# VectorE takes the third row sum into the first in four quarters, and two sum units a head go to TensorE one pair later

## The chip, the cores and the metric

One core of a Trainium2 chip runs the whole program. The metric is device time in microseconds (us) of that core, from one launch; the table below gives the median of three runs and the one execution that the hardware profiler recorded.

## The reference

A transformer block with adaptive layer norm, in float32. Input x is 2 x 2048 x 512. The parts that matter here:

```
h = layernorm(x) * (1 + ca) + sa
q, k, v = split(h @ Wqkv.T)                 # 2 batches x 16 heads, 32 numbers a head
attn = softmax(q @ k.T / sqrt(32))          # 32 heads of 2048 x 2048
x = x + ga * (attn @ v @ Wproj.T + bproj)
h = layernorm(x) * (1 + cb) + sb
x = x + gb * (fwht(silu(h @ W1.T) * (h @ W3.T)) @ W2.T)
```

The change concerns the divisor of the softmax, the sum of the exponentials over the keys for each query.

## The kernel before

The program runs in stages: weights are prepared, q, k and v are projected, then comes attention (`attend`), the output projection and the feed-forward part. Only attention changes. It goes over 32 heads (`HEADS`), and each engine has its own program with a `step(g)` for each head, so that the order of the work on an engine is the order in which the code issues it; the engines meet through semaphores.

A head has 64 numbers n: 16 key tiles of 128 keys times 4 stretches of 512 queries. For each n three things happen.

- TensorE computes a matmul for the row maxima of a head to come (line 892, `maximum`, into one of the four banks of `pmax`), and VectorE reduces that bank to 128 maxima (line 1071, `reduce`). The maxima run `EARLY` = 16 numbers ahead of the next head. The banks form a ring: a bank may be written again when VectorE has read what was in it four places before (`ring_free`).
- TensorE computes the scores of the head (line 937, `score`, three banks `pexp`), with the maxima already in the contraction, and ScalarE takes the exponentials into `prob` (line 1033).
- The order on TensorE is maximum, score, maximum, score (`ORDER`). Eight numbers, two key tiles, make a pair. Behind each pair stands a burst: `weigh` (line 946) multiplies two key tiles of exponentials with v. In the pair that holds n = 31 (`UNIT_AFTER`) the sum units of the head before come first.

The sum over the keys is mostly made off TensorE. GpSimd adds key tiles into three sums, 128 x 2048 each (line 1144, `add`): tiles 0 to 3 into sum 0, 5 and 6 into sum 1, and 7, 9, 11 and 13 into sum 2 (`POOLED`). The other six tiles are added into sums 0 and 1 by DMAs that GpSimd issues and that accumulate as they write (line 1155, `carry`; `CARRIED`, `CARRY_TO`). Sums 0 and 1 have two buffers and sum 2 has one (`BUFS`). What is left is a sum over 128 partitions: one sum unit for each of the three sums (lines 950 to 965) multiplies it with a matrix of ones, four matmuls of 32 x 512 in float32, each of them two passes in the trace, and all twelve accumulate in one bank of the ring, which ScalarE then copies out (line 1048, `read_sum`). SyncE stores the row (line 834), loads it again as 128 x 16 in the step of the next head, VectorE takes the reciprocal at n = 36 (line 1092, `invert`), SyncE spreads it, and GpSimd multiplies the head's context with it (line 1161, `divide`). The last head makes its sums on TensorE alone (line 972, `add_up`).

At n = 48 the maxima of the next head are turned (line 897) and split by VectorE (lines 1082 and 1084), and SyncE writes them as two rows next to q (line 821).

Of the kernel before, what the change touches and what calls it, by code (L numbers as in the profile page):

```python
# [11 lines left out]
ALU = mybir.AluOpType  # L12
# [637 lines left out]
POOLED = ((0, 1, 2, 3), (5, 6), (7, 9, 11, 13))  # L650
CARRIED = (4, 8, 10, 12, 15, 14)
CARRY_TO = (0, 1, 0, 1, 0, 1)
UNITS = len(POOLED)
ADDS = sum(len(g) - 1 for g in POOLED)
TURN_AFTER, UNIT_AFTER = 48, 31
INVERT_AT = 36
LOAD_AT = 16
RING_ORDER = []
for _n in range(NM):
# [7 lines left out]
def adds_until(kt):  # L667

    n = 0
    for g in POOLED:  # L670
        for i, k in enumerate(g):
            n += i > 0
            if k == kt:
                return n + (i == 0)
    raise ValueError(kt)
# [17 lines left out]
def attend(nc, keep, scratch):  # L693
# [11 lines left out]
    with ExitStack() as ctx:  # L705
# [3 lines left out]
        def sem(name):  # L709
            return ctx.enter_context(nc.semaphore(name))  # L710
# [34 lines left out]
        last_added = sem("b_last_added")  # L745
        merged = [sem(f"b_merged{i}") for i in range(len(CARRIED))]
        add_done = sem("b_add_done")
        ctx_read = sem("b_ctx_read")
        sum_read = sem("b_sum_read")
        sum_out = sem("b_sum_out")  # L750
# [19 lines left out]
        def exists(g):  # L770

            return 0 <= g < HEADS
# [25 lines left out]
        def group_sum(k, g):  # L798

            return gsum[:, sum(BUFS[:k]) + g % BUFS[k], :]  # L800

        with nc.Block() as block:
# [85 lines left out]
            def _(pe):  # L888
# [61 lines left out]
                def unit(g, k):  # L950

                    if k == 0:
                        if exists(g + 2):
                            ring_free(g + 1, "unit")
                        else:
                            pe.wait_ge(m_split, 2 * HEADS)
                    if LAST_CARRY[k] is None:
                        pe.wait_ge(add_done, ADDS * g + adds_until(POOLED[k][-1]))
                    else:
                        pe.wait_ge(merged[LAST_CARRY[k]], 16 * (g + 1))  # L960
                    for j in range(QJ):
                        last = pe.matmul(pmax[j * HD:(j + 1) * HD, ring_bank("unit"), :], ones[:, :],
                                         group_sum(k, g)[:, j * TOK:(j + 1) * TOK], start=(k == 0),
                                         stop=(k == UNITS - 1))
                    last.then_inc(unit_done, 1)
# [98 lines left out]
            @block.vector  # L1064
            def _(dve):
                dve.memset(ones[:, :], 1.0).then_inc(ones_set, 1)

                def reduce(count, u, par, bank):

                    dve.wait_ge(mm_max, count)  # L1070
                    dve.tensor_reduce(mxp[:, par, u // QJ, u % QJ:u % QJ + 1], pmax[:, bank, :], X,  # L1071
                                      ALU.max).then_inc(mx_done, 1)

                def rows_max(h, par):
                    dve.wait_ge(mx_done, NM * (h + 1))
                    dve.tensor_reduce(mx[:, par, :], mxp[:, par, :, :], X, ALU.max).then_inc(mx_all, 1)

                def split_max(h):
                    dve.wait_ge(mx_turned, h + 1)
                    if exists(h - 1):  # L1080
                        dve.wait_ge(m_row, 32 * h)
                    dve.tensor_scalar(mrow[:, HI, :], pmax[0:KT, ring_bank("turn"), 0:P], -1.0, None, ALU.mult).then_inc(m_split, 1)
                    dve.wait_ge(m_split, 2 * h + 1)
                    dve.scalar_tensor_tensor(out=mrow[:, LO, :], in0=pmax[0:KT, ring_bank("turn"), 0:P], scalar=-1.0,
                                             in1=mrow[:, HI, :], op0=ALU.mult, op1=ALU.subtract).then_inc(m_split, 1)

                def invert(g):

                    dve.wait_ge(sum_in, 16 * (g + 1))
                    if exists(g - 1):  # L1090
                        dve.wait_ge(rec_out, 16 * g)
                    dve.reciprocal(recc[:, :], sumc[:, :]).then_inc(inverted, 1)

                def divide_last():

                    dve.wait_ge(last_added, KT)
                    dve.reciprocal(sumo[:, :], pmax[:, LAST_BANK, :]).then_inc(last_inverted, 1)
                    dve.wait_ge(last_inverted, 1)
                    dve.wait_ge(pv_done, KT * HEADS)
                    dve.wait_ge(divided, LAST)  # L1100
                    dve.wait_ge(out_done[LAST % OUT], OUTS * (LAST // OUT))
                    dve.tensor_tensor(ctxo[:, LAST % OUT, :], pctx[:, :], sumo[:, :], ALU.mult).then_inc(divided, 1)

                def step(g):
                    for n in range(NM):
                        if n == INVERT_AT and exists(g - 2):
                            invert(g - 2)
                        u = EARLY + n
                        if u < NM:
                            if exists(g + 1):  # L1110
                                reduce(NM * g + NM + u + 1, u, (g + 1) % 2, ring_bank(n))
                        elif exists(g + 2):
                            reduce(NM * g + NM + u + 1, u - NM, g % 2, ring_bank(n))
                        if u == NM - 1 and exists(g + 1):
                            rows_max(g + 1, (g + 1) % 2)
                        if n == TURN_AFTER and exists(g + 1):
                            split_max(g + 1)

                for u in range(EARLY):
                    reduce(u + 1, u, 0, u % MR)  # L1120
                step(-1)
                dve.wait_ge(bias_hi, 1)
                dve.tensor_tensor(blow[:, :], braw[:, :], bias[0:1, :], ALU.subtract).then_inc(bias_lo, 1)
                heads(step)
                invert(LAST - 1)
                divide_last()

            @block.gpsimd
            def _(pool):
                def exp_ready(g, kt):  # L1130
                    pool.wait_ge(exp_done, NM * g + QJ * (kt + 1))

                def add(g, k, m):

                    kt = POOLED[k][m]
                    exp_ready(g, kt)
                    if m == 1:
                        if g >= BUFS[k]:
                            pool.wait_ge(unit_done, UNITS * (g - BUFS[k]) + k + 1)
                        a = prob_tile(g, POOLED[k][0])  # L1140
                    else:
                        pool.wait_ge(add_done, ADDS * g + adds_until(kt) - 1)
                        a = group_sum(k, g)
                    pool.tensor_tensor(group_sum(k, g), a, prob_tile(g, kt), ALU.add).then_inc(add_done, 1)  # L1144

                def carry(g, i):

                    k, kt = CARRY_TO[i], CARRIED[i]
                    exp_ready(g, kt)
                    before = [n for n in range(i) if CARRY_TO[n] == k]  # L1150
                    if before:
                        pool.wait_ge(merged[before[-1]], 16 * (g + 1))
                    else:
                        pool.wait_ge(add_done, ADDS * g + adds_until(POOLED[k][-1]))
                    pool.dma_start(group_sum(k, g), prob_tile(g, kt), accum_op=ALU.add).then_inc(merged[i], 16)  # L1155

                def divide(g):

                    pool.wait_ge(ctx_read, g + 1)
                    pool.wait_ge(rec_in, 16 * QJ * (g + 1))  # L1160
                    pool.tensor_tensor(ctxo[:, g % OUT, :], ctxo[:, g % OUT, :], recb[:, :], ALU.mult).then_inc(divided, 1)

                def head(g):

                    for m in (1, 2, 3):
                        add(g, 0, m)
                    carry(g, 0)
                    add(g, 1, 1)
                    carry(g, 1)
                    add(g, 2, 1)  # L1170
                    carry(g, 2)
                    add(g, 2, 2)
                    carry(g, 3)
                    if g >= 2:
                        divide(g - 2)
                    add(g, 2, 3)
                    carry(g, 4)
                    carry(g, 5)

                pool.memset(bias_ones[:, :].bitcast(F32), 1.0).then_inc(bias_set, 1)  # L1180
                pool.memset(kst[KR:KR + 2, :, :].bitcast(F32), 1.0).then_inc(stack_ones, 1)
                for g in range(LAST):
                    head(g)
                divide(LAST - 2)
                divide(LAST - 1)
# [585 lines left out]
```

## Time and profile before

| | |
|---|---|
| median of 3 runs | 3243.81 us (3242.89 to 3248.81) |
| the profiled execution | 3243.02 us, its span 3241.2 us |
| granted TensorE clock, mean over the span | 0.979 of 2.4 GHz |
| busy: PE, DVE, ACT, POOL | 3146.9, 1848.7, 1515.0, 1284.4 us |

PE is TensorE's matmuls, DVE VectorE, ACT ScalarE, POOL GpSimd, SPq the queue of SyncE. The busy time is the union of an engine's instructions; matmuls are pipelined, so that the next one starts before the last one ends, and a busy PE need not be at its peak. Times in the timelines count from the span's start. A released wait is named behind an instruction in brackets, with the idle time that it ended.

### The profile page before, as it was taken

To read this page: it belongs to the slowest core of one execution; us is meant where nothing else is said; L and a number is where in the kernel's file an instruction comes from. 1 tells how busy PE (TensorE), PEld (TensorE's weight loads), DVE (VectorE), ACT (ScalarE), POOL (GpSimd) and SP (SyncE) were. 2 spreads that over 40 slices of the span, in tenths; PEclk is the share of its full clock that TensorE was granted. 3 is DMA by queue.
4 is the path that set the end of the run, shared out by engine and by line. 5 is a ranking of instruction groups with operands and counts; after the bars stand their busy time and mean duration, and the time that the engine had idled before them with its cause. 6 is when DMAs were issued, how large, how long until landed. Compare 5 with 4: busy or idle time off the path is not lost. (4 is left out here: it accounts for less than half of the span.)

```text
span 3241.2 us, 42015 instructions
## 1 busy us (share of the span) xinstructions
PE 3146.9 (97%) x15868; PEld 2124.6 (66%) x15868; DVE 1848.7 (57%) x3153; ACT 1515.0 (47%) x2852; POOL 1284.4 (40%) x480
## 2 busy tenths in 40 slices
PE   6999799999999999999999997979999999999998
PEld 5877455555555555555555552758888888888887
DVE  4444487788788787887887861643323323233232
ACT  3333156666666666666766664443222222222221
POOL 2222067777787777777777870000000000000000
PEclk8999689999999999999999998989999999999999
DMA  6665548888888888888888873652212112121111
GB/s 232 194 192 170 145 102 165 176 184 174 172 184 175 179 178 175 183 174 175 182 174 175 185 151 84 238 206 88 81 56 71 44 59 72 33 72 46 59 59 33
DMA packets 148633, 445.37 MB, mean 137 GB/s; under 512 B 26833, under 2 KB 44497, under 8 KB 113362
## 3 DMA queue, kind: packets, MB, share of 16 engines
q0 software_dynamic: 28448, 203.44, 31.0%
q1 hardware_dynamic: 118930, 239.25, 25.1%
q8 instruction: 128, 2.10, 0.3%
q14 instruction: 71, 0.58, 0.1%
q10 hardware_dynamic: 1056, 0.00, 0.0%
HBM read 166.85 MB, written 80.21 MB: 76 GB/s over the span
## 5 line engine op out<-in xcount | busy, mean ns | idle before, releaser
L1071 DVE TENSOR_REDUCE mxp<-pmax 128x1 f32<-128x512 f32 x2048 | 1251.1, 680 | 298.2 <-PE pmax L892 298.2
L1033 ACT ACTIVATE prob<-pexp 128x512 f32<-128x512 f32 x2048 | 1031.4, 624 | 449.0 <-PE pexp L937 446.7
L892 PE MATMUL pmax<-kst,qst 96*128 96x512 f32 x2048 | 856.9, 426 | 19.0 <-DMA v<-v_scratch 16.5
L937 PE MATMUL pexp<-qst,kst 98*128 98x512 f32 x2048 | 818.6, 402 | 3.1 <-ACT prob L1033 3.1
L892 PEld LDWEIGHTS pmax<-kst,qst 96*128 96x128 f32 x2048 | 396.8, 194 | 319.6 <-DVE mxp L1071 166.0
L1144 POOL TENSOR_TENSOR gsum<-gsum,prob 128x2048 f32<-128x2048 f32 x124 | 577.2, 4655 | 22.4 <-ACT prob L1033 13.5
L1144 POOL TENSOR_TENSOR gsum<-prob 128x2048 f32<-128x2048 f32 x93 | 429.8, 4622 | 198.9 <-ACT prob L1033 198.7
L946 PE MATMUL pctx<-prob,v 128*32 128x512 f32 x4096 | 494.6, 599 | 0.0
L937 PEld LDWEIGHTS pexp<-qst,kst 98*128 98x128 f32 x2048 | 386.4, 189 | 139.8 <-ACT prob L1033 21.4
L1653 DVE TENSOR_TENSOR hid<-sil,pl 128x512 f32<-128x512 f32 x128 | 88.0, 688 | 638.6 <-PE pl L51 631.0
L51 PE MATMUL pg<-h2f,w 128*128 128x512 f32 x1536 | 371.1, 391 | 1.0 <-issue 1.0
L51 PE MATMUL pof<-w,gs 128*128 128x512 f32 x1536 | 370.3, 390 | 0.0
L51 PE MATMUL pl<-h2f,w 128*128 128x512 f32 x1536 | 369.1, 389 | 0.0
L51 PEld LDWEIGHTS pg<-h2f,w 128*128 128x128 f32 x1536 | 289.7, 189 | 61.8 <-issue 1.6
L51 PEld LDWEIGHTS pl<-h2f,w 128*128 128x128 f32 x1536 | 288.4, 188 | 59.8
L51 PEld LDWEIGHTS pof<-w,gs 128*128 128x128 f32 x1536 | 287.4, 188 | 59.1
L1578 ACT ACTIVATE sil<-pg 128x512 f32<-128x512 f32 x128 | 76.5, 598 | 442.7 <-PE pg L51 442.7
L946 PEld LDWEIGHTS pctx<-prob,v 128*32 128x32 f32 x4096 | 110.3, 109 | 241.5 <-ACT prob L1033 127.5
L1584 ACT ACTIVATE gs<-hid 128x512 fp32r<-128x512 f32 x128 | 80.9, 632 | 325.8 <-DVE hid L1653 325.8
L1155 POOL DMA_DIRECT2D gsum<-prob x186 | 161.7, 898 | 168.7 <-ACT prob L1033 160.2
L51 PE MATMUL ps_qkv<-ht,wqk 128*128 128x512 f32 x768 | 185.4, 401 | 8.7 <-DVE ht L574 8.7
L51 PEld LDWEIGHTS ps_qkv<-ht,wqk 128*128 128x128 f32 x768 | 144.9, 190 | 45.0 <-issue 10.9
(118 smaller groups left out, 1688.8 us busy)
## 6 DMA issues: line engine op xcount, KB each, us to landing
gsum<-prob POOLq DMA_DIRECT2D x186, 1024.0 KB, 7.8
w<-w_scratch SPq DMA_DIRECT2D x128, 256.0 KB, 2.6
qst<-q_scratch SPq DMA_DIRECT2D x96, 256.0 KB, 4.2
kst<-k_scratch SPq DMA_DIRECT2D x96, 256.0 KB, 6.2
xin<-in_L_attn_query_dram SPq DMA_DIRECT2D x16, 1024.0 KB, 8.6
q_scratch<-obq SPq DMA_DIRECT2D x32, 512.0 KB, 5.0
k_scratch<-obq SPq DMA_DIRECT2D x32, 512.0 KB, 3.7
v_scratch<-vst SPq DMA_DIRECT2D x8, 1024.0 KB, 5.6
```

The lines of the kernel that those rows point to most:

```text
L51: last = pe.matmul(out, stationary(a, c), moving(b, c), start=start and i == 0, stop=stop and i == n - 1)
L892: pe.matmul(pmax[:, bank, :], qst[0:KR, slot, qt * P:(qt + 1) * P], kst[0:KR, slot, kc * TOK:(kc + 1) * TOK], start=True, stop=True).then_ ...
L937: pe.matmul(pexp[:, score_bank(g, n), :], kst[:, slot_of(g), kt * P:(kt + 1) * P], qst[:, slot_of(g), j * TOK:(j + 1) * TOK], start=True, ...
L946: last = pe.matmul(pctx[j * HD:(j + 1) * HD, :], v[:, slot_of(g), kt, :], prob_tile(g, kt)[:, j * TOK:(j + 1) * TOK], start=(kt == 0), sto ...
L1033: act.activation(prob_tile(g, kt)[:, j * TOK:(j + 1) * TOK], pexp[:, score_bank(g, n), :], ACT.Exp, scale=SCALE).then_inc(exp_done, 1)
L1071: dve.tensor_reduce(mxp[:, par, u // QJ, u % QJ:u % QJ + 1], pmax[:, bank, :], X, ALU.max).then_inc(mx_done, 1)
L1144: pool.tensor_tensor(group_sum(k, g), a, prob_tile(g, kt), ALU.add).then_inc(add_done, 1)
L1155: pool.dma_start(group_sum(k, g), prob_tile(g, kt), accum_op=ALU.add).then_inc(merged[i], 16)
L1578: act.activation(sil[:, :], pg[:, h % 2, :], ACT.Silu).then_inc(silu, 1)
L1584: act.activation(gs[:, h % 2, HI, :], hid[:, :], ACT.Copy).then_inc(g_hi, 1)
L1653: dve.tensor_tensor(hid[:, :], sil[:, :], pl[:, h % 2, :], ALU.mult).then_inc(prod, 1)
```

## The change

VectorE adds sum 2 of a head into sum 0, in four quarters of 128 x 512, in the step of the next head, in front of its reductions n = 24, 26, 28 and 30 (`MERGE_AT`, `take_third`). The first quarter waits for the last carry into sum 0 and for GpSimd's adds of the head before. Only sums 0 and 1 then go to TensorE (`UNITS` = 2), and they go behind n = 39 in place of n = 31, so that their bank has another place in the ring too. The first unit waits for the four quarters; GpSimd's first add into the only buffer of sum 2 waits for them as well, in place of the third unit.

```diff
-UNITS = len(POOLED)
+UNITS = 2
 ADDS = sum(len(g) - 1 for g in POOLED)
-TURN_AFTER, UNIT_AFTER = 48, 31
+TURN_AFTER, UNIT_AFTER = 48, 39
 INVERT_AT = 36
+MERGE_AT = (24, 26, 28, 30)
...
+        third_in = sem("b_third_in")
...
-                    if LAST_CARRY[k] is None:
-                        pe.wait_ge(add_done, ADDS * g + adds_until(POOLED[k][-1]))
+                    if k == 0:
+                        pe.wait_ge(third_in, QJ * (g + 1))
                     else:
                         pe.wait_ge(merged[LAST_CARRY[k]], 16 * (g + 1))
...
+                def take_third(g, j):
+
+                    if j == 0:
+                        dve.wait_ge(merged[LAST_CARRY[0]], 16 * (g + 1))
+                        dve.wait_ge(add_done, ADDS * (g + 1))
+                    part = slice(j * TOK, (j + 1) * TOK)
+                    dve.tensor_tensor(group_sum(0, g)[:, part], group_sum(0, g)[:, part], group_sum(UNITS, g)[:, part],
+                                      ALU.add).then_inc(third_in, 1)
...
                 def step(g):
                     for n in range(NM):
+                        if n in MERGE_AT and exists(g - 1):
+                            take_third(g - 1, MERGE_AT.index(n))
                         if n == INVERT_AT and exists(g - 2):
                             invert(g - 2)
...
                     if m == 1:
-                        if g >= BUFS[k]:
+                        if k == UNITS:
+                            pool.wait_ge(third_in, QJ * g)
+                        elif g >= BUFS[k]:
                             pool.wait_ge(unit_done, UNITS * (g - BUFS[k]) + k + 1)
```

## Rows read from the trace of the kernel before

**Rows 1.** Groups by line: form and count, busy us, mean ns, idle before.

```profile
L962 PE MATMUL pmax<-gsum,ones 128*32 128x512 f32 x744 | 86.2, 596 | 0.0
...
L1369 DVE TENSOR_TENSOR x<-x,xin 128x512 f32<-128x512 f32 x32 | 19.9, 684 | 0.0
...
L1048 ACT ACTIVATE sumo<-pmax 128x512 f32<-128x512 f32 x31 | 18.5, 597 | 61.3 <-PE pmax L962 61.3
```

**Rows 2.** Timeline of TensorE in one head: start us, length us, line.

```profile
976.43 0.50 PE L892 MATMUL pmax<-kst,qst 96*128 96x512 f32 x1
...
980.07 0.39 PE L937 MATMUL pexp<-qst,kst 98*128 98x512 f32 x1
980.39 2.78 PE L962 MATMUL pmax<-gsum,ones 128*32 128x512 f32 x24
982.99 1.90 PE L946 MATMUL pctx<-prob,v 128*32 128x512 f32 x16
984.82 0.50 PE L892 MATMUL pmax<-kst,qst 96*128 96x512 f32 x1
...
990.63 0.50 PE L892 MATMUL pmax<-kst,qst 96*128 96x512 f32 x1
...
1000.01 0.50 PE L892 MATMUL pmax<-kst,qst 96*128 96x512 f32 x1
```

**Rows 3.** Timeline of VectorE in the same head.

```profile
971.20 4.88 DVE L1071 TENSOR_REDUCE mxp<-pmax 128x1 f32<-128x512 f32 x8 [0.92 <-PE pmax L892]
976.97 4.88 DVE L1071 TENSOR_REDUCE mxp<-pmax 128x1 f32<-128x512 f32 x8 [0.90 <-PE pmax L892]
...
999.29 0.67 DVE L1071 TENSOR_REDUCE mxp<-pmax 128x1 f32<-128x512 f32 x1
```

**Rows 4.** Timeline of GpSimd in the same head.

```profile
964.03 4.58 POOL L1144 TENSOR_TENSOR gsum<-prob 128x2048 f32<-128x2048 f32 x1 [3.82 <-ACT prob L1033]
968.76 9.33 POOL L1144 TENSOR_TENSOR gsum<-gsum,prob 128x2048 f32<-128x2048 f32 x2
978.64 0.87 POOL L1155 DMA_DIRECT2D gsum<-prob  x1 [0.55 <-ACT prob L1033]
979.44 4.66 POOL L1144 TENSOR_TENSOR gsum<-prob 128x2048 f32<-128x2048 f32 x1
988.03 0.87 POOL L1155 DMA_DIRECT2D gsum<-prob  x1 [3.93 <-ACT prob L1033]
...
1013.29 4.58 POOL L1144 TENSOR_TENSOR gsum<-prob 128x2048 f32<-128x2048 f32 x1 [3.81 <-ACT prob L1033]
```

**Rows 5.** DMA issues: KB each, median us from issue to landing.

```profile
gsum<-prob POOLq DMA_DIRECT2D x186, 1024.0 KB, 7.8
```

**Rows 6.** Timeline of VectorE in the projection stage, single instructions.

```profile
116.91 1.64 DVE L574 TENSOR_TENSOR ht<-full,ht 128x512 fp32r<-128x512 f32 x1
...
118.48 2.89 DVE L574 TENSOR_TENSOR ht<-full,ht 128x512 fp32r<-128x512 f32 x1
```

**Rows 7.** Timeline of GpSimd in the same stretch.

```profile
115.60 2.40 POOL L622 TENSOR_TENSOR w2n<-w2t 128x1024 f32<-128x1024 f32 x1
...
118.08 2.73 POOL L622 TENSOR_TENSOR w2n<-w2t 128x1024 f32<-128x1024 f32 x1
```

**Rows 8.** Line 574 by itself: ns min/median/max, first and last start us.

```profile
L574 DVE TENSOR_TENSOR ht<-full,ht x32: 677/687/2892, 46.3 to 306.0; 128x512 fp32r<-128x512 f32 x32
```

**Rows 9.** Stretches: length; PE, PEld, DVE, ACT, POOL busy; granted clock; DMA share; GB/s.

```profile
352.80:356.30 3.50, 0.00 (x0) 0.00 (x0) 0.06 (x1) 0.60 (x1) 0.00 (x0) 1.00 0.53 158
356.40:369.20 12.80, 0.00 (x0) 0.00 (x0) 0.09 (x1) 0.00 (x0) 5.41 (x2) 0.50 0.86 205
...
2171.50:2175.60 4.10, 4.10 (x10) 3.23 (x11) 1.68 (x3) 1.40 (x2) 0.00 (x0) 0.50 0.84 305
...
1947.00:1950.30 3.30, 3.30 (x17) 0.62 (x17) 0.00 (x0) 1.25 (x3) 0.00 (x0) 0.50 1.13 226
```

**Rows 10.** Timeline of TensorE in the last head.

```profile
1947.47 3.34 PE L946 MATMUL pctx<-prob,v 128*32 128x512 f32 x16
```

## Prediction

> **What bounds the kernel now.** All of the change lies in the attention stage. M(n), q(n) and r(n) stand for the n-th matmul of line 892, matmul of line 937 and reduction of line 1071 in a head's step; a pair is eight n with the burst behind them. I read first the groups of instructions by line, then the timeline of one head in steady state, engine by engine. The pattern comes again 49.26 us later (964.03 and 1013.29 [rows 4]), so the shown head stands for heads 1 to 30.
>
> TensorE sets the pace. It issues M and q back to back; pair 3 (n 24 to 31) runs from M(24) at 976.43 to q(31) at 980.07, then come the three sum units (980.39 to 982.99, 2.60 us, 0.867 each), then line 946 (1.83 us), and M(32) goes out at 984.82 [rows 2]. A pair without units takes 990.63 - 984.82 = 5.81 us. VectorE's eight reductions take 4.88 us of it, one each 0.60 us ((4.88 - 0.69)/7, with 0.69 for the last), and then it waits 0.92 or 0.90 us for the next M [rows 3]. So VectorE has about 0.9 us to spare in a pair, and 2.6 more in pair 3 alone, under the units.
>
> The link between the two is the ring of four banks: M(n) needs r(n-4). When VectorE is late this shows: a reduction that began at 999.29 ended at 999.96, and the M behind it started at 1000.01, 0.05 later [rows 2, 3].
>
> GpSimd is not a bound, but it matters what it does in pair 3. The adds of group 0 follow the exponentials of the second key tile: 964.03, then two back to back from 968.76, which end at 978.09; a DMA issue at 978.64; the add of group 1 from 979.44 to 984.10; then nothing until 988.03 [rows 4].
>
> **The change part by part.** *Removed:* one unit of three, for 31 heads. The 744 matmul passes of line 962 become 496 [rows 1]; by the timeline each head's burst loses 0.867 us, 26.9 us in all if nothing is late.
>
> *Moved:* the two other units and their bank go from pair 3 to pair 4, ScalarE's read of the sums with them. M(43) waits for that read in place of M(35); as now, the weighing burst of 1.83 us and several M lie between. On SyncE the store of the sums stays behind the four loads of the inverse and in front of the maxima's rows, which need the turn at n = 48; the sums themselves are wanted only in the next head. I cost all this at nothing. Without that cover it would be at most the read itself, 597 ns a head [rows 1]. GpSimd's new wait, on the quarters of the head before, stands ahead of an add that needs key tile 9, so of pair 4: the quarters are over by then.
>
> *Added:* four VectorE instructions T1 to T4 of 128x512 f32, both inputs in SBUF, before r(24), r(26), r(28) and r(30). T1 also waits for the last carry into sum 0. The carries' issue lies before GpSimd's idle time that ends at 964.03, and a carry lands 7.8 us (median) after issue [rows 4, 5], by about 968; VectorE comes to T1 at 976.0, so this wait costs nothing.
>
> Alone, such an instruction lasts 684 ns [rows 1] and, like a reduction, 0.60 us of the queue. But the trace shows a second price. In the projection stage VectorE's line 574, with the same shape and two inputs in SBUF, has a median of 687 ns and a maximum of 2892 [rows 8]. The long ones lie beside GpSimd's adds: one began at 116.91, in the middle of an add from 115.60 to 118.00, and ended at 118.55; the next add was issued at 118.08, before the next line 574 (118.48), and ran to 120.81; that line 574 ended at 121.37 [rows 6, 7]. So whichever comes second stands still until the other is through: VectorE ends 0.56 us after the add, and its next instruction, which starts some 0.08 before that end (0.69 less 0.60), 0.48 after the add. GpSimd's adds in attention are of the same kind and last 4.6 us.
>
> The Trainium skill ("SBUF — State Buffer", Who interferes with whom) says the same of a VectorE instruction with two SBUF inputs against a GpSimd instruction that reads SBUF, and lets the issue order decide. Another of its pages ("Perfetto Trace Analysis", Optimizing Scalar/DVE Operations) speaks of a lock only for VectorE's two-port operations, which this add is not; by that sentence alone the quarters would cost only their own time, the third rival below.
>
> Between 0.60 us a quarter and 0.60 plus a whole add (4.7) I place each by the timeline:
> - T1 is issued at 976.0, inside the add that ends at 978.09. Held. r(24) starts 978.57, r(25) 979.17, T2 is due at 979.77.
> - The add of group 1 is issued at 979.44, 0.33 us ahead of T2. Held until 984.10. r(26) starts 984.58 and ends 985.26; r(27) ends 985.86.
> - T3 (985.78) and T4 (987.58) fall into GpSimd's idle time: 0.60 each. r(28) starts at 986.38, r(31) at 988.78.
>
> Now TensorE, by M(n) = end of r(n-4) + 0.05: M(28) 979.30, M(29) 979.90, M(30) 985.31, M(31) 985.91. At full clock q(31) follows 0.24 later, as one matmul does the next now ((980.07 - 976.43)/15), and the burst 0.32 after q(31), at 986.47, without units, and M(32) goes out at 988.30, 3.48 us late. Pair 4 takes 5.81 + 2 x 0.867 = 7.54, and about 0.4 more, as VectorE is half a microsecond behind and has the reciprocal at n = 36 to do. M(40): 996.24 in place of 990.63. That is **5.6 us a head**, and nothing gives it back, as TensorE sets every other pair.
>
> Between q(29) and M(30) TensorE stands for some 4.8 us. The granted clock was still 1.00 from 352.80 to 356.30, just after the matmuls of the projection had ended, and 0.50 from 356.40 on, within a stop of some 16 us; after another stop it was still 0.50 through 4.1 us of matmuls without a break. In the last head it was 0.50 from 1947.00 to 1950.30, with no stop in front at all, only scores that waited for ScalarE [rows 9]. So I expect the fall to 1.2 GHz in the gap of most heads, and a return some 4.1 us after 985.31. Half of that is lost, 2.05; but M(31)'s remaining wait (0.13) and the 0.4 of pair 4 then cost nothing: 1.5 net. Bounds: 0 if the clock holds, 3 if it stays low twice as long. That line 946 suffers fully shows in the last head: its burst took 3.34 us in a stretch at 0.50 [rows 9, 10] against 1.90 at full clock [rows 2].
>
> The Trainium skill ("TensorE: Matmul & The Clock Gate", HAM oscillation — how this bites in real kernels) describes a loop that waits in each round and loses the clock in each round. By that rule the fall comes in all 30 heads, the sum I take; with the clock held the result is the first rival's.
>
> *Sum:* heads 1 to 30 each 5.6 + 1.5 = 7.1 us, 213. Head 31 has no M, no reductions and no GpSimd adds in its step: it gains its unit, 0.9. The profiled execution took 3243.0 us (span 3241.2), 0.8 below the median of 3243.8. 3243.0 + 213 - 0.9 = **3455 us**, 6.5% slower.
>
> **The rivals.**
> - *The clock holds in the gap.* The gap of 4.8 us is shorter than the stop in the rows; the last head, where it fell without one, speaks against it. Then 30 x 5.6 - 0.9 = 167: 3410 us.
> - *T2 gets in ahead of GpSimd's add.* The margin is 0.33 us. The add then ends at about 984.6 and T3, due at 981.57, is held: r(28) ends 985.76, r(30) 987.56, and M(32) to M(39) run at VectorE's pace. TensorE gets its weighing burst done meanwhile, M(40) goes out at about 995.0: 4.4 us a head, 3374 us, or up to 3419 with a fall of the clock.
> - *Nothing is held (the other side).* If the adds in attention don't shut VectorE out, T1 lies in the 0.9 us of idle time and the rest makes VectorE late: r(26) ends 979.45, so M(30) goes out 0.14 late, M(31) 0.27; after the burst (without units 1.83) M(36) to M(39) again wait for r(32) to r(35), and M(40) comes at 990.46, 0.17 earlier than now. 30 x 0.17 + 0.9 = 6: 3237 us, no change; if the ring hid even that, 3216. It decides if T1 lasts under about 1 us. Against it speaks every row of line 574 beside an add.
> - *More is held:* the clock low for two such spells or a third quarter held: beyond 3490 us.
>
> **How the numbers follow.** Chances: forecast 0.57; clock holds 0.14; T2 first 0.16; nothing held 0.08; more 0.05. The range 3370 to 3490 takes in the first three with the clock's price up to 2.6 us a head (the bound of 3 gives 3500) and leaves out the last two, 0.13. A run of this kernel can tell about 0.2% from no change (6 us). "Nothing held" lies at that limit: 0.04 same, and 0.04 faster, if the ring hides more. The others are slower: 0.92.
>
> **What the changed profile would show.** Line 962 with 496 passes; a new VectorE group of 124 tensor_tensor with a mean well over 684 ns, in three kinds, half near 0.7 us, a quarter near 2.6 (T1) and a quarter near 4.9 (T2); in each of heads 1 to 30 one gap of some 5 us in front of M(30), put down to the reduction; many spells of clock 0.50 in the attention stage; a head period near 56 us. A period of 49 with quarters of 0.7 us throughout would overthrow the argument; T3 as the long one would mean the third case; one period near 55 without clock spells the second.

## The result and the profile after

The changed kernel takes 3471.81 us (median of 4 runs, 3470.13 to 3474.61), the kernel before 3246.31 beside it: a ratio of 1.0692, 95% interval 1.0679 to 1.0704. That is 225.5 us slower; 3455 was forecast, with a range of 3370 to 3490. Line numbers are two higher in the parts of TensorE, ScalarE and VectorE that are shown (L892 is now L894, L937 L939, L946 L948, L1071 L1073) and 15 higher in GpSimd's (L1144 is L1159).

The groups by line show the new instruction and the smaller sum unit, in the columns of [rows 1]:

```profile
L1102 DVE TENSOR_TENSOR gsum<-gsum 128x512 f32<-128x512 f32 x124 | 268.4, 2166 | 16.6 <-DMA gsum<-prob 16.6
L964 PE MATMUL pmax<-gsum,ones 128*32 128x512 f32 x496 | 61.2, 612 | 0.0
L894 PE MATMUL pmax<-kst,qst 96*128 96x512 f32 x2048 | 885.2, 440 | 179.5 <-DVE mxp L1073 163.3 <-DMA v<-v_scratch 16.2
```

The quarters have a mean of 2166 ns where an undisturbed one has about 0.68 us. The maxima's matmuls now wait 163.3 us for a reduction. Before the change it was 2.5 us:

```profile
L892 PE MATMUL pmax<-kst,qst 96*128 96x512 f32 x2048 | 856.9, 426 | 19.0 <-DMA v<-v_scratch 16.5 <-DVE mxp L1071 2.5
```

The 16.6 us that one quarter waits for a carry lie in the last head, where VectorE has nothing else to do.

The timelines of one head in steady state, VectorE, GpSimd and TensorE, which answer to [rows 3], [rows 4] and [rows 2]:

```profile
1050.63 2.63 DVE L1102 TENSOR_TENSOR gsum<-gsum 128x512 f32<-128x512 f32 x1
1053.19 1.27 DVE L1073 TENSOR_REDUCE mxp<-pmax 128x1 f32<-128x512 f32 x2
1054.39 4.85 DVE L1102 TENSOR_TENSOR gsum<-gsum 128x512 f32<-128x512 f32 x1
1059.16 1.27 DVE L1073 TENSOR_REDUCE mxp<-pmax 128x1 f32<-128x512 f32 x2
1060.36 0.68 DVE L1102 TENSOR_TENSOR gsum<-gsum 128x512 f32<-128x512 f32 x1
```

```profile
1038.67 4.59 POOL L1159 TENSOR_TENSOR gsum<-prob 128x2048 f32<-128x2048 f32 x1 [3.83 <-ACT prob L1035]
1043.40 9.31 POOL L1159 TENSOR_TENSOR gsum<-gsum,prob 128x2048 f32<-128x2048 f32 x2
...
1054.08 4.59 POOL L1159 TENSOR_TENSOR gsum<-prob 128x2048 f32<-128x2048 f32 x1
```

```profile
1054.85 0.40 PE L939 MATMUL pexp<-qst,kst 98*128 98x512 f32 x1
1059.89 0.79 PE L894 MATMUL pmax<-kst,qst 96*128 96x512 f32 x1 [4.64 <-DVE mxp L1073]
...
1061.89 3.64 PE L948 MATMUL pctx<-prob,v 128*32 128x512 f32 x16
1065.46 0.80 PE L894 MATMUL pmax<-kst,qst 96*128 96x512 f32 x1
...
1069.71 1.92 PE L964 MATMUL pmax<-gsum,ones 128*32 128x512 f32 x16
```

T1 begins inside GpSimd's third add, which ends at 1052.71 (1043.40 + 9.31), and ends 0.55 behind it, at 1053.26. GpSimd's next add is issued at 1054.08, T2 at 1054.39; the add ends at 1058.67 and T2 at 1059.24, 0.57 behind. T3 lasts 0.68, and so does T4. r(26) follows T2, and M(30) goes out at 1059.89, after 4.64 us in which TensorE ran nothing; M(32) goes out at 1065.46.

The granted clock in stretches of that head and the start of the next, in the columns of [rows 9]:

```profile
1045.00:1055.80 10.80, 9.54 (x48) 5.37 (x44) 9.96 (x12) 7.11 (x14) 10.11 (x4) 1.00 0.82 194
1056.00:1066.00 10.00, 6.11 (x21) 2.26 (x22) 8.03 (x9) 1.19 (x2) 2.67 (x1) 0.50 0.36 73
1066.20:1113.80 47.60, 45.65 (x253) 25.55 (x251) 40.71 (x64) 32.55 (x64) 36.32 (x14) 1.00 0.81 170
1114.00:1120.60 6.60, 3.41 (x12) 1.56 (x16) 6.60 (x8) 1.19 (x2) 1.97 (x1) 0.50 0.42 86
```

The clock falls to 1.2 GHz between 1055.8 and 1056.0, some 0.6 us after TensorE's last matmul (1054.85 + 0.40), and is at 2.4 again some 6.2 us after M(30). The matmuls that run meanwhile are stretched: the weighing burst of line 948 takes 3.64 us, where it took 1.90 [rows 2]. Read in the same way, the clock falls in the stop of each of heads 1 to 30, from 0.6 to 3.7 us after the last matmul, and is back from 3.4 to 6.7 us after M(30), 5.2 on the mean. So the heads are not all alike: their periods, from T1 to T1, lie between 56.0 and 57.5 us, 56.9 on the mean, and the one shown, with 57.29, is among the longer ones.

### The profile page after: what moved, and what is told of

It reads as the page before. It is cut to its first block and busy times, and to the rows that moved or that the text cites. A ratio compares the mean times of both kernels' runs of the same rounds, so it can differ in the third digit from the quotient of the medians.

```text
span 3470.3 us, 41675 instructions
## 1 busy us (share of the span) xinstructions
PE 3216.4 (93%) x15620; PEld 2133.5 (61%) x15620; DVE 2105.4 (61%) x3277; ACT 1525.6 (44%) x2852; POOL 1284.4 (37%) x480
## 5 line engine op out<-in xcount | busy, mean ns | idle before, releaser
L1073 DVE TENSOR_REDUCE mxp<-pmax 128x1 f32<-128x512 f32 x2048 | 1257.8, 679 | 270.5 <-PE pmax L894 270.5
L1035 ACT ACTIVATE prob<-pexp 128x512 f32<-128x512 f32 x2048 | 1042.0, 621 | 694.6 <-PE pexp L939 692.3
L894 PE MATMUL pmax<-kst,qst 96*128 96x512 f32 x2048 | 885.2, 440 | 179.5 <-DVE mxp L1073 163.3
L939 PE MATMUL pexp<-qst,kst 98*128 98x512 f32 x2048 | 834.6, 409 | 3.1 <-ACT prob L1035 3.1
L894 PEld LDWEIGHTS pmax<-kst,qst 96*128 96x128 f32 x2048 | 406.1, 199 | 530.6 <-DVE mxp L1073 346.2
L1159 POOL TENSOR_TENSOR gsum<-gsum,prob 128x2048 f32<-128x2048 f32 x124 | 577.4, 4657 | 35.5 <-ACT prob L1035 26.6
L948 PE MATMUL pctx<-prob,v 128*32 128x512 f32 x4096 | 536.5, 643 | 0.0
L1159 POOL TENSOR_TENSOR gsum<-prob 128x2048 f32<-128x2048 f32 x93 | 427.2, 4594 | 199.4 <-ACT prob L1035 199.3
L939 PEld LDWEIGHTS pexp<-qst,kst 98*128 98x128 f32 x2048 | 397.0, 194 | 133.2 <-ACT prob L1035 22.5
L948 PEld LDWEIGHTS pctx<-prob,v 128*32 128x32 f32 x4096 | 115.4, 115 | 273.9 <-ACT prob L1035 146.1
L1102 DVE TENSOR_TENSOR gsum<-gsum 128x512 f32<-128x512 f32 x124 | 268.4, 2166 | 16.6 <-DMA gsum<-prob 16.6
```

The lines of the kernel that those rows point to most:

```text
L894: pe.matmul(pmax[:, bank, :], qst[0:KR, slot, qt * P:(qt + 1) * P], kst[0:KR, slot, kc * TOK:(kc + 1) * TOK], start=True, stop=True).then_ ...
L939: pe.matmul(pexp[:, score_bank(g, n), :], kst[:, slot_of(g), kt * P:(kt + 1) * P], qst[:, slot_of(g), j * TOK:(j + 1) * TOK], start=True, ...
L948: last = pe.matmul(pctx[j * HD:(j + 1) * HD, :], v[:, slot_of(g), kt, :], prob_tile(g, kt)[:, j * TOK:(j + 1) * TOK], start=(kt == 0), sto ...
L1035: act.activation(prob_tile(g, kt)[:, j * TOK:(j + 1) * TOK], pexp[:, score_bank(g, n), :], ACT.Exp, scale=SCALE).then_inc(exp_done, 1)
L1102: dve.tensor_tensor(group_sum(0, g)[:, part], group_sum(0, g)[:, part], group_sum(UNITS, g)[:, part], ALU.add).then_inc(third_in, 1)
```

## The experiments

**e1_one_input: the same VectorE time, but only one input in SBUF.** The third sum doesn't get into the divisor.

```diff
...
-                    dve.tensor_tensor(group_sum(0, g)[:, part], group_sum(0, g)[:, part], group_sum(UNITS, g)[:, part],
-                                      ALU.add).then_inc(third_in, 1)
+                    dve.tensor_reduce(spare[:, j:j + 1], group_sum(UNITS, g)[:, part], X, ALU.max).then_inc(third_in, 1)
```

> The quarters are replaced by VectorE reductions of the same 128x512 piece of sum 2, one input in SBUF in place of two, at the same places and with the same waits; the divisor lacks the third sum. If the loss comes from GpSimd's adds shutting out a two-input instruction: no long quarters, each near 0.68 us, no gap of 4.6 us on TensorE, no spells at clock 0.50 in heads 1 to 30, and a time near 3240 us (3225 to 3252), as in the prediction's rival in which nothing is held. If it comes from four more instructions on VectorE between the maxima, that is from the ring: near the changed kernel's 3472 us.

Measured: 3236.74 us, ratio to the kernel before 0.9973 (0.9961 to 0.9984). Groups by line:

```profile
L1103 DVE TENSOR_REDUCE spare<-gsum 128x1 f32<-128x512 f32 x124 | 83.7, 677 | 16.6 <-DMA gsum<-prob 16.6
```

Four more instructions at these places, with the same waits, cost nothing that the unit doesn't give back: 17 us beside e2 below, which has none (3236.7 - 3219.6), or 0.6 a head. The ring of four banks and VectorE's time are not the cause of the loss. This kernel changes two things at once, the second input and the size of the output. That the output doesn't matter can be read from the projection stage of the kernel before, where VectorE's line 584 writes 128x512 to SBUF, with one input in PSUM and one in SBUF, beside GpSimd's adds. Its timeline, and GpSimd's:

```profile
62.71 0.69 DVE L584 TENSOR_TENSOR obq<-ps_qkv,obq 128x512 fp32r<-128x512 f32 x1 [1.24 <-ACT obq L534]
65.51 0.69 DVE L584 TENSOR_TENSOR obq<-ps_qkv,obq 128x512 fp32r<-128x512 f32 x1 [2.11 <-ACT obq L534]
```

```profile
61.12 4.88 POOL L622 TENSOR_TENSOR w2t<-w2n 128x1024 f32<-128x1024 f32 x2
```

Both instructions begin within the two adds and take 0.69 us. The whole of line 584, in the columns of [rows 8]:

```profile
L584 DVE TENSOR_TENSOR obq<-ps_qkv,obq x64: 679/692/693, 59.6 to 342.2; 128x512 fp32r<-128x512 f32 x64
```

Of its 64 instructions 17 begin within such an add, and none takes more than 693 ns. Of the 32 of line 574, which has both inputs in SBUF, six begin within one and take 1643 to 2892 ns; the others take 690 at most. So it is the second input in SBUF.

**e2_no_quarters: the removal and the move alone.** The third sum doesn't get into the divisor, and GpSimd's wait for the quarters goes with them.

```diff
-                    if k == 0:
-                        pe.wait_ge(third_in, QJ * (g + 1))
-                    else:
-                        pe.wait_ge(merged[LAST_CARRY[k]], 16 * (g + 1))
+                    pe.wait_ge(merged[LAST_CARRY[k]], 16 * (g + 1))
...
-                        if n in MERGE_AT and exists(g - 1):
-                            take_third(g - 1, MERGE_AT.index(n))
...
```

> Only the removal and the move: two units a head in the later pair, no quarters on VectorE; the divisor lacks the third sum. This measures the term of 0.867 us a head by itself. If the later place of the units and of ScalarE's read costs nothing: 3246 - 27 = 3219 us (3214 to 3224). If the move has a price of its own: up to 3246.

Measured: 3219.64 us, 0.9917 (0.9900 to 0.9934), 26.5 us under the 3246.13 of the kernel before beside it. The unit is worth what its timeline says (26.9), and the later pair costs nothing that shows within the interval, some 5 us either way.

**e3_fill: the gap filled with matmuls.** Every result stays.

```diff
+FILL_AT, FILL = 30, 20
...
+                def fill(g):
+                    n = FILL_AT
+                    kt, j = n // QJ, n % QJ
+                    pe.wait_ge(exp_done, NM * g + n - ER + 1)
+                    for i in range(FILL):
+                        pe.matmul(pexp[:, score_bank(g, n), :], kst[:, slot_of(g), kt * P:(kt + 1) * P],
+                                  qst[:, slot_of(g), j * TOK:(j + 1) * TOK], start=True, stop=True)
...
+                                if m == FILL_AT and exists(g - 1) and exists(g + 1):
+                                    fill(g)
                                 ahead(g, m)
```

> The changed kernel with 20 more score matmuls in each of heads 1 to 30, in the gap in front of M(30), into the bank that q(30) is about to write; nothing of the result changes. They take 20 x 0.215 = 4.3 us of the 4.6 us in which TensorE stands, so VectorE's waits stay as they are, but TensorE does not stand. If part of the loss is the clock's: no spells at 0.50 in heads 1 to 30 and 5.6 us a head, near 3415 us (3405 to 3430). If the clock's spells cost nothing beyond the wait for VectorE: 3472 us or a little more.

Measured: 3414.39 us, 1.0518 (1.0501 to 1.0536). Doing 600 matmuls more makes the kernel 57 us faster than the changed one. The stretch of heads 1 to 30 of the two kernels, first the changed one, then this one:

```profile
470.00:2170.00 1700.00, 1538.57 (x8158) 827.76 (x8150) 1434.51 (x2137) 1009.41 (x1974) 1152.53 (x418) 0.93 0.73 152
```

```profile
470.00:2100.00 1630.00, 1604.02 (x8709) 907.88 (x8701) 1433.32 (x2137) 1000.87 (x1958) 1144.52 (x414) 1.00 0.75 158
```

The mean clock is 1.00 in place of 0.93, and VectorE is as busy as in the changed kernel (1433 us): its waits for GpSimd are all there. TensorE's timeline in one head shows that the filling adds no wait of its own. The 20 matmuls take 4.71 us, not the 4.3 that were expected, and still M(30) waits 0.17 us for its reduction behind them:

```profile
1035.85 4.71 PE L948 MATMUL pexp<-qst,kst 98*128 98x512 f32 x20
1040.73 0.50 PE L895 MATMUL pmax<-kst,qst 96*128 96x512 f32 x1 [0.17 <-DVE mxp L1084]
```

So the two parts of the loss are told apart: the clock's is 3471.8 - 3414.4 = 57.4 us, 1.9 a head, and what is left is (3414.4 - 3246.1 + 0.9) / 30 = 5.64 us a head.

**e4_gpsimd: GpSimd adds the third sum itself**, in the idle time behind its add of group 1.

```diff
-TURN_AFTER, UNIT_AFTER = 48, 39
+TURN_AFTER, UNIT_AFTER = 48, 47
...
-                        if n in MERGE_AT and exists(g - 1):
-                            take_third(g - 1, MERGE_AT.index(n))
...
+                def merge(g):
+                    pool.wait_ge(merged[LAST_CARRY[0]], 16 * (g + 1))
+                    pool.wait_ge(add_done, ADDS * (g + 1))
+                    pool.tensor_tensor(group_sum(0, g), group_sum(0, g), group_sum(UNITS, g), ALU.add).then_inc(third_in, 1)
...
                     add(g, 1, 1)
+                    if g:
+                        merge(g - 1)
                     carry(g, 1)
...
```

> GpSimd itself adds sum 2 into sum 0, in one instruction of 128x2048 behind its add of group 1, where it was idle for 3.9 us before the change; two units a head behind n = 47, nothing new on VectorE. If the trouble is only who meets whom: the add takes 4.6 us, the carry behind it starts some 0.7 us late, nothing waits, and the time is near 3219 us, better than both kernels. If GpSimd has no room for it: its adds and carries fall behind, the exponentials wait for tiles, and the time is over 3246 us.

Measured: 3218.15 us, 0.9913 (0.9897 to 0.9930): 28 us (0.9%) under the kernel before beside it, and as fast as e2, which leaves the third sum out. GpSimd's timeline of a head:

```profile
1024.08 4.66 POOL L1180 TENSOR_TENSOR gsum<-gsum 128x2048 f32<-128x2048 f32 x1
1028.61 0.95 POOL L1168 DMA_DIRECT2D gsum<-prob  x1
1029.21 4.97 POOL L1157 TENSOR_TENSOR gsum<-prob 128x2048 f32<-128x2048 f32 x1
```

The new add fills the 3.9 us for which GpSimd had waited at this place [rows 4] and half a microsecond more. The carry and the add behind it now follow without a wait, and GpSimd still gets through a head in time: it waits 3.75 us for the exponentials before its first add of this head, where it waited 3.82 [rows 4].

**e5_later: the quarters where GpSimd isn't adding.**

```diff
-TURN_AFTER, UNIT_AFTER = 48, 39
+TURN_AFTER, UNIT_AFTER = 48, 47
-MERGE_AT = (24, 26, 28, 30)
+MERGE_AT = (35, 38, 41, 44)
```

> The quarters stay on VectorE with both inputs in SBUF, but stand in front of r(35), r(38), r(41) and r(44), and the units behind n = 47. There GpSimd has ended its add of group 1, and its next add already waits for the fourth quarter, as it overwrites the only buffer of sum 2. If only the meeting with GpSimd's adds costs: all quarters near 0.68 us, no gaps near 4.6 us, and 3220 to 3240 us, under the kernel before (VectorE has 2.4 us more to do in two pairs with 0.9 us to spare in each, and the four banks to hide the rest). If four two-input quarters cost VectorE more than that by themselves: over 3246.

Measured: 3258.60 us, 1.0046 (1.0028 to 1.0064). The first half came true, the second did not: no quarter is held, and still the kernel is 13.5 us (0.5%) slower than before. The timelines of VectorE and TensorE in pairs 4 and 5 of a head:

```profile
1037.89 0.68 DVE L1102 TENSOR_TENSOR gsum<-gsum 128x512 f32<-128x512 f32 x1
...
1045.89 2.48 DVE L1073 TENSOR_REDUCE mxp<-pmax 128x1 f32<-128x512 f32 x4
```

```profile
1035.55 0.50 PE L894 MATMUL pmax<-kst,qst 96*128 96x512 f32 x1
...
1041.75 0.50 PE L894 MATMUL pmax<-kst,qst 96*128 96x512 f32 x1
...
1046.62 1.92 PE L964 MATMUL pmax<-gsum,ones 128*32 128x512 f32 x16 [0.46 <-DVE mxp L1073]
...
1050.20 0.49 PE L894 MATMUL pmax<-kst,qst 96*128 96x512 f32 x1
```

Pair 4 takes 6.20 us where a pair takes 5.81, and pair 5 takes 8.45 where 7.54 would do with two units: 1.3 us a head, against 0.87 from the unit. VectorE works without a stop from the first quarter to the end of pair 5. I had counted the idle time of two pairs and the banks; but the units, under which VectorE catches up, come only behind the last quarter, and by then TensorE has waited.

**e6_gate: GpSimd's add of group 1 waits for the quarters**, so that only T1 is held.

```diff
+                    if g:
+                        pool.wait_ge(third_in, QJ * g)
                     add(g, 1, 1)
```

> The changed kernel, but GpSimd's add of group 1 waits for the fourth quarter, so that T2 meets nobody; T1 still meets the third add of group 0. By the prediction's reckoning: T1 near 2.6 us, T2 to T4 near 0.68, M(30) and M(31) about 1.8 us late, the unit gives 0.87 back, no long gap and so no spell at 0.50: about 1 us a head, 3276 us (3265 to 3290). If the hold of T2 is not what opens the gap in front of M(30): near 3472.

Measured: 3300.76 us, 1.0171 (1.0152 to 1.0189), 11 us over the expected range. The quarters are as expected, and so is M(30), about 1.7 us late; the clock is not. VectorE's timeline in two heads, TensorE's in the second, and the clock in the first head, in a stretch of the second and in heads 1 to 30:

```profile
992.36 2.63 DVE L1102 TENSOR_TENSOR gsum<-gsum 128x512 f32<-128x512 f32 x1
...
1042.91 2.64 DVE L1102 TENSOR_TENSOR gsum<-gsum 128x512 f32<-128x512 f32 x1
...
1046.67 0.68 DVE L1102 TENSOR_TENSOR gsum<-gsum 128x512 f32<-128x512 f32 x1
```

```profile
1046.21 0.50 PE L894 MATMUL pmax<-kst,qst 96*128 96x512 f32 x1 [0.69 <-DVE mxp L1073]
...
1048.01 0.64 PE L894 MATMUL pmax<-kst,qst 96*128 96x512 f32 x1 [0.47 <-DVE mxp L1073]
```

```profile
992.40:1042.80 50.40, 49.27 (x277) 26.81 (x273) 43.82 (x73) 33.75 (x66) 38.48 (x15) 1.00 0.82 172
...
1048.30:1051.50 3.20, 3.20 (x12) 1.05 (x15) 3.20 (x7) 1.19 (x2) 0.46 (x1) 0.50 1.09 223
...
470.00:2000.00 1530.00, 1495.11 (x8138) 807.23 (x8132) 1306.20 (x2136) 1007.70 (x1971) 1152.16 (x417) 0.98 0.80 169
```

In the second head the clock falls though no stop is longer than 0.69 us. In the first it stays up from T1 to T1, beside stops of 0.67 and 0.46 us. It falls in 15 of the 30 heads, and no run shows what decides in which. The kernel loses 1.9 us a head ((3300.8 - 3245.1 + 0.9) / 30), 0.9 more than expected. The first head lasts 50.55 us (1042.91 - 992.36), 1.3 more than the 49.26 of before; so some 0.3 of the miss lies in the waits themselves, 0.2 of it in pair 4, which takes 7.75 us in place of 7.54. The remaining 0.6 is put down to the clock: most heads in which it falls last 51.8 to 52.0. Taking away the hold of T2 alone takes away 171 of the 225 us.

**e7_order: T2 one place earlier**, ahead of GpSimd's add.

```diff
-MERGE_AT = (24, 26, 28, 30)
+MERGE_AT = (24, 25, 28, 30)
```

> T2 stands in front of r(25) in place of r(26), so it is issued some 0.27 us before GpSimd's add of group 1 and not 0.33 us behind it. If the one that is issued first goes first: T2 near 0.7 us, GpSimd's add as much later, and T3 is held in its place, some 3.3 us, in front of r(28), where the weighing burst lies between; about 4.2 us a head without the clock, 3371 us (3360 to 3420 with spells at 0.50). If GpSimd goes first all the same: T2 held in front of r(25), the gap in front of M(29), and 3470 us or more.

Measured: 3371.59 us, 1.0387 (1.0369 to 1.0406). VectorE's timeline, and GpSimd's:

```profile
1181.64 0.68 DVE L1102 TENSOR_TENSOR gsum<-gsum 128x512 f32<-128x512 f32 x1
...
1184.04 3.26 DVE L1102 TENSOR_TENSOR gsum<-gsum 128x512 f32<-128x512 f32 x1
```

```profile
1181.94 4.81 POOL L1159 TENSOR_TENSOR gsum<-prob 128x2048 f32<-128x2048 f32 x1
```

T2 is issued 0.30 us before the add and passes in 0.68; the add lasts 4.81 in place of 4.59, and T3 is held in T2's place until 0.55 after it. A place among the reductions, with the work unchanged, is worth 100 us. That the time came out as reckoned to the microsecond is in part luck, for the 4.2 us a head were reckoned without the clock, and the clock does fall in some heads. A head in which it doesn't, and the fall in another:

```profile
1178.50:1231.60 53.10, 50.27 (x281) 26.40 (x273) 46.49 (x73) 34.40 (x66) 38.63 (x15) 1.00 0.78 165
...
1349.20:1355.90 6.70, 6.70 (x20) 4.16 (x24) 5.58 (x10) 3.72 (x7) 1.39 (x2) 0.50 0.40 79
```

The first lasts 53.16 us from T1 to T1 (1178.48 to 1231.64), 3.9 more than before; the second 55.62 (1337.90 to 1393.52); it is one of six such heads. So the wait costs 3.9 us a head, and the clock some 0.4 on the mean.

**e8_half_adds: GpSimd's add of group 1 in two halves.**

```diff
+                    if (k, m) == (1, 1):
+                        half = slice(0, S // 2)
+                        pool.tensor_tensor(group_sum(k, g)[:, half], a[:, half], prob_tile(g, kt)[:, half], ALU.add)
+                        half = slice(S // 2, S)
+                        pool.tensor_tensor(group_sum(k, g)[:, half], a[:, half], prob_tile(g, kt)[:, half],
+                                           ALU.add).then_inc(add_done, 1)
+                        return
```

> The changed kernel, but GpSimd makes its add of group 1 as two instructions of 128x1024 and not one of 128x2048. If a quarter is held for as long as the one GpSimd instruction that is ahead of it lasts: T2 some 2.8 us in place of 4.85, then the second half waits for T2 and holds T3 in its turn, some 1.5 us; TensorE's wait in front of M(30) falls from 4.6 to 2.4 us, and what is left lies beside the weighing burst: about 4.2 us a head without the clock, 3372 us (3360 to 3410 with spells at 0.50). If a quarter waits until GpSimd has nothing more to add, T2 stays near 4.85 us and the time near 3472.

Measured: 3407.27 us, 1.0494 (1.0476 to 1.0511). VectorE's timeline, and GpSimd's:

```profile
1091.85 2.70 DVE L1102 TENSOR_TENSOR gsum<-gsum 128x512 f32<-128x512 f32 x1
...
1095.67 1.64 DVE L1102 TENSOR_TENSOR gsum<-gsum 128x512 f32<-128x512 f32 x1
```

```profile
1091.58 2.41 POOL L1161 TENSOR_TENSOR gsum<-prob 128x1024 f32<-128x1024 f32 x1
1093.90 2.86 POOL L1163 TENSOR_TENSOR gsum<-prob 128x1024 f32<-128x1024 f32 x1
```

T2 ends 0.56 after the first half, the second half takes 0.45 longer than the first, and T3 waits for it. The hold lasts as long as the one instruction ahead. The time is at the upper end of the range: 5.4 us a head ((3407.3 - 3247.4 + 0.9) / 30) against 4.2 without the clock. The clock falls in each of this kernel's heads too; its mean over them is 0.94:

```profile
470.00:2100.00 1630.00, 1532.15 (x8117) 823.22 (x8109) 1399.86 (x2137) 1003.78 (x1963) 1162.35 (x444) 0.94 0.75 158
```

How much of the 5.4 is the clock's was not measured here; no head of this run keeps it up.

## Why the prediction was right

- *The unit removed* (0.867 us a head, 26.9 in all): 26.5 by e2. Right, and the move to the later pair is free, as costed.
- *The hold of the quarters*: T1 was to last 2.6 us and T2 4.9, the others about 0.7; they last 2.63, 4.85 and 0.68. The race between T2 and GpSimd's add, with a forecast margin of 0.33 us, was lost by 0.31. Counted from the end of GpSimd's third add, T2 was due 1.68 us later and M(30) 7.22; they came 1.68 and 7.18 later. e1 shows that the second input is what costs, e7 that the issue order decides and e8 that a hold ends with the one instruction ahead. Right.
- *What the hold costs TensorE without the clock* (5.6 us a head, 3410 us): 5.64 by e3, whose time is 3414.4. Right.
- *The clock* (1.5 us a head): 1.9 by e3. The mechanism was right and this term was too small. I let the clock return 4.1 us after M(30), a figure from one row; it takes 3.4 to 6.7 us, 5.2 on the mean. The forecast fell 16.8 us short. The clock makes 12.4 of that (57.4 - 45) and the hold 1.2 (30 x 0.04); the rest is the kernel before, which took 3246.3 us beside the changed one and 3243.0 in the execution that I started from.
- *The rivals.* Nothing held: 3237 was worked out, and e1, where nothing is held, takes 3236.7. T2 first: 3374 was worked out, and e7, which makes T2 go first from an earlier place, takes 3371.6; there the wait was reckoned too long (4.4 us a head against 3.9) and the clock makes up for it, which is luck. Both were sound as mechanisms and did not happen in the changed kernel. The clock did not hold: it fell in all 30 heads. Of "more is held" neither part came: T3 and T4 pass in 0.68 us, and the clock's price stays under the bound of 3 us a head.
- *The shape of the profile.* 496 passes, 124 quarters in three kinds, one gap of 4.6 us in front of M(30) and the clock spells are there. The head period of near 56 us came out at 57.29 in the head shown (1038.67 to 1095.96) and at 56.9 on the mean.

What stays open: why the clock falls and comes back sooner in one head than in the next, and in e6 in one head and not in the other; no run here varied that alone.

## What to carry to other kernels

Before work moves to VectorE, look at whether it reads two operands from SBUF and what GpSimd runs at that moment: in these runs such an instruction cost its own 0.6 us or the rest of a GpSimd add, and the place in the queue decided which. Its own time is not free either: in e5, where no quarter is held, the loss of 1.3 us a head is more than the removed unit gives back. An engine's idle share says little here; VectorE had idle time in every pair, but it was GpSimd's own idle time, 3.9 us at one place of the head, that could take the work for nothing. And a stop of TensorE, which sets the pace here, was paid for twice: 5.6 us a head in the wait and 1.9 in the clock behind it.

## What the hardware showed beyond that

Twenty useless matmuls in each gap made the kernel faster, 3414.4 us against 3471.8. And the clock fell not only in stops of 4.6 us: in e6 it fell beside stops of 0.69 and 0.47 us, and in only 15 of 30 heads that have such stops. The hold goes both ways: in e7 a GpSimd add that was issued behind a quarter took 4.81 us in place of 4.59.
